# Two attention heads stacked into the two row halves of the array, with twelve smaller transfers per half

## The chip, the core and the metric

The program runs on one core of a Trainium2 chip. The metric is the device time of one execution in microseconds (us). The core's engines work beside each other and meet at semaphores: PE (TensorE, matrix products into the PSUM banks; PEld is its weight loads), DVE (VectorE), ACT (ScalarE), POOL (GpSimd) and SP (SyncE, which here issues all transfers).

## The reference

A tokenizer, an attention block and a mixture of experts come first, a second mixture comes last. In between stand eight transformer layers on 2 x 288 tokens of width 192, with 12 heads of 16; the change lies in them:

```python
def _msa(xn, qw, qb, kw, kb, vw, vb):
    xh = xn.reshape(xn.shape[0], xn.shape[1], H, DH)
    q = jnp.einsum('bshd,hed->bshe', xh, qw) + qb
    k = jnp.einsum('bshd,hed->bshe', xh, kw) + kb
    v = jnp.einsum('bshd,hed->bshe', xh, vw) + vb
    scores = jnp.einsum('bshe,bthe->bhst', q, k) / jnp.sqrt(jnp.float32(DH))
    attn = jax.nn.softmax(scores, axis=-1)
    out = jnp.einsum('bhst,bthd->bshd', attn, v)
    return out.reshape(xn.shape[0], xn.shape[1], D)
...
for l in range(L):
    out = out + _msa(_layernorm(out, ln1_g[l], ln1_b[l]), qw[l], qb[l], kw[l], kb[l], vw[l], vb[l])
    h = _layernorm(out, ln2_g[l], ln2_b[l])
    h = jax.nn.gelu(h @ w1[l].T + b1[l], approximate=False)
    out = out + (h @ w2[l].T + b2[l])
```

## The kernel before

**How the layers are staged.** Each layer handles the two batch entries b = 0, 1 in two halves. `half(s, b, n, mlp_of, project_of)` runs the attention of one entry and, between its steps, the MLP and then the next projection of the other entry. There are 16 halves: one opens the layers (`begin`, no MLP beside it), 14 run in the loop (`body`), one closes them (`end`, no projection beside it). Every engine walks the same order; what an engine has nothing to do for is skipped. No planner sets it.

**Stacked rows.** The scores need more than the one rounded pass of float32r, so q and k are split into a high and a low part, and three of the four products are summed by stacking them along the contraction: `qk_stack` has 128 partitions, and one head takes 3 x 16 = 48 of them (`PART_ROWS`, step 8). The other partitions hold zeros or, on the k side from partition 96, ones. Partition 127 on the q side later receives minus the row maximum, so that the second product gives scores with the maximum subtracted. SP's `stack` writes one head per 128 partitions: three transfers for each c (six heads), six in a half.

**The two products.** In the first 18 steps of a half, `row` (L1372) computes two heads' scores of 96 queries by 288 keys from partitions 0 to 126, and DVE's `row` (L1605) takes the negated maximum into `minus_max`. `shift` (L1383) turns these maxima by a product with the identity, ACT copies them and SP puts them into partition 127. In the next nine steps, `scores` (L1399) computes the shifted scores, keys by queries, in four products, ACT's `exps` (L1494) exponentiates, and `weigh` (L1413) multiplies by the values: four heads at once, each in its own 32 columns of the array.

**What stands between them.** Beside the row steps PE runs the other entry's MLP: `up` (L687, two f32 products of 128 columns, each two passes) in steps 6 to 11, `down` (L1446, three f32 products of 96 columns, two passes each) from step 13. `shift` stands between rows 12 and 13, `turn_back` (L1420), `warm` (L1427) and `turn` (L1336) in steps 0, 3 and 4. Beside the exp steps it runs `turn` after step 1, `turn_back` in steps 3 and 6, `query` (L1349, six float32r products) in steps 3 and 4 and `values` (L1360) in steps 5 to 7. PE takes them strictly in this order.

**Before the layers.** POOL presets `qk_stack` and other tensors (L1531 to L1543) right after the reciprocal roots for the first mixture, while DVE normalizes that mixture's input (`xn`, L185).

**Tiles of the array.** The built program says for each product how the array is cut, as rows x columns. Before, all of `row` and `scores` are 128x128, and so are `up`, `down`, `query` and `values`; `weigh` is 128x32 at four column positions; `shift` is marked 128x32; the first attention's output projection (L687, a_proj_w) alternates 128x128 and 64x128.

Of the kernel before, what the change touches and what calls it, by code (L numbers as in the profile page):

```python
# [48 lines left out]
LAYERS, MLP, MLPC = 8, 768, 6  # L49
HALF = D // 2  # L50
GROUPS = HEADS // 2
PART_ROWS = (1, 5, 2)
PART_STEP = 8
SHIFT_ROW = 127
QUADS = 3

E2, H2, H2C = 8, 768, 6
# [19 lines left out]
def build(nc, a, out):  # L77
# [8 lines left out]
    with ctx:  # L86
# [568 lines left out]
        qk_w_parts = rb("qk_w_parts", [128, 2, 2, 2 * HALF], F32R)  # L655
        qk_parts = rb("qk_parts", [HALF, 2, 4, TOK], F32R)

        qk_stack = rb("qk_stack", [128, B, HEADS, 2, TOK], F32R)
        minus_max = rb("minus_max", [TILE, NT, HEADS], F32R)
        shift_rows = rb("shift_rows", [HEADS // 2, 2, TOK], F32R)  # L660
        probs = rb("probs", [128, 4, 2, TOK])
        v_ext = rb("v_ext", [128, TILES, HEADS, 32])
# [442 lines left out]

        ROWS = NT * GROUPS
        QK_UNITS = 4
        PARTS = 3
        STEPS = QUADS * NT
        UNITS = 2 * STEPS  # L1110

# [166 lines left out]
        def layers_sync_loop(sp):  # L1278
            class Sync(Steps):
                def stack(self, b, n, c):  # L1280
                    heads = slice(c * HEADS // 2, (c + 1) * HEADS // 2)
                    picks = (slice(0, 3, 2), slice(0, 4, 3), slice(1, 3))
                    for part, pick in enumerate(picks):
                        if part == 0:
                            sp.wait_ge(hi_ready[b], n * QK_UNITS + 2 * c + 2)
                        if part == 1:
                            sp.wait_ge(lo_ready[b], n * QK_UNITS + 2 * c + 2)
                        sp.dma_start(qk_stack[PART_ROWS[part]:128:PART_STEP, b, heads, :, :].bitcast(F32),
                                     qk_parts[:, c, pick, :].bitcast(F32)).then_inc(stacked[b][c], 16)

                def shift(self, b, n, c):
                    sp.wait_ge(shift_copied[b], 2 * n + c + 1)
                    sp.dma_start(qk_stack[SHIFT_ROW:SHIFT_ROW + 1, b, c * HEADS // 2:(c + 1) * HEADS // 2, 0, :].bitcast(F32),
                                 shift_rows[:, c, :].bitcast(F32)).then_inc(shift_in[b][c], 16)

                def load_project(self, n):
                    sp.wait_ge(v_done[1], n * NT + NT)
                    load_qkv(sp, n + 1)
                    sp.wait_ge(v_ready[1], n * NT + NT)
                    load_project_vectors(sp, n + 1)  # L1300

                def load_mlp(self, n):
                    sp.wait_ge(up_done1[1], n * MLPC + MLPC)
                    load_w1(sp, n + 1)
                    sp.wait_ge(gelu_ready[1], n * MLPC + MLPC)
                    sp.wait_ge(r_biased[1], n + 1)
                    load_mlp_vectors(sp, n + 1)
                    sp.wait_ge(down_done1[1], n * NT + NT)
                    load_w2(sp, n + 1)

            s = Sync()
            begin(s)
            with sp.Fori(0, LAYERS - 1) as n:
                body(s, n)
            end(s)
            n = LAYERS - 1
            sp.wait_ge(up_done1[1], n * MLPC + MLPC)
            load_w1(sp, n + 1)
            sp.wait_ge(down_done1[1], n * NT + NT)
            load_w2(sp, n + 1)  # L1320
            sp.dma_start(w1[64:128, 1, :], a["w1_b"][n + 1]).then_inc(w1_in, 16)
            with sp.Fori(0, E2 - 1) as e:
                sp.wait_ge(w_lo, e * 2 + 2 * E1 + 1)
                load_w1(sp, e + LAYERS + 1)
                sp.dma_start(w1[64:128, 1, :], one("w1_b", e + LAYERS + 1)).then_inc(w1_in, 16)
                sp.wait_ge(w_lo, e * 2 + 2 * E1 + 2)
                load_w2(sp, e + LAYERS + 1)

        def layers_tensor(pe):
            class Tensor(Steps):  # L1330
# [34 lines left out]
                def row(self, b, n, u):  # L1365
                    g, j = divmod(u, NT)
                    if u % (ROWS // 2) == 0:
                        pe.wait_ge(stacked[b][2 * u // ROWS], (n + 1) * PARTS * 16)
                    if u >= 2:
                        pe.wait_ge(row_taken[b], n * ROWS + u - 1)  # L1370
                    for r in range(2):
                        last = nc.tensor.matmul(bank[0:TILE, 2 * (u % 2) + r, 0:TOK],  # L1372
                                                qk_stack[0:SHIFT_ROW, b, 2 * g + r, 0, j * TILE:(j + 1) * TILE],
                                                qk_stack[0:SHIFT_ROW, b, 2 * g + r, 1, :],
                                                start=True, stop=True)
                    last.then_inc(row_scores[b], 1)

                def shift(self, b, n, c):
                    pe.wait_ge(row_taken[b], n * ROWS + (c + 1) * ROWS // 2)
                    if c == 1:  # L1380
                        pe.wait_ge(shift_copied[b], 2 * n + 1)
                    for j in range(NT):
                        last = nc.tensor.matmul(bank[0:HEADS // 2, 5, j * TILE:(j + 1) * TILE], minus_max[:, j, c * HEADS // 2:(c + 1) * HEADS // 2],  # L1383
                                                ident_r[:, :], start=True, stop=True)
                    last.then_inc(shift_turned[b], 1)

                def scores(self, b, n, k):
                    quad, t = divmod(k, NT)
                    for h in range(2):
# [7 lines left out]
                            pe.wait_ge(probs_ready[b], n * UNITS + u - 1)  # L1397
                        for r in range(2):
                            last = nc.tensor.matmul(bank[0:TILE, 2 * (u % 2) + r, 0:TOK],  # L1399
                                                    qk_stack[:, b, 2 * g + r, 1, t * TILE:(t + 1) * TILE],  # L1400
                                                    qk_stack[:, b, 2 * g + r, 0, :],
                                                    start=True, stop=True)
                        last.then_inc(scores_done[b], 1)

# [44 lines left out]
                        last.then_inc(down_done1[b], 1)  # L1449

            s = Tensor()
            pe.wait_ge(presets, 4)
            begin(s)
            with pe.Fori(0, LAYERS - 1) as n:
                body(s, n)
# [2 lines left out]
        def layers_scalar(act):  # L1458
# [45 lines left out]
                        nc.scalar.activation(table_carrier[:, :], eps5[0:1, 0:1], ACT.Exp)  # L1504

            s = Scalar()
            act.wait_ge(presets, 4)
            begin(s)
            with act.Fori(0, LAYERS - 1) as n:
                body(s, n)  # L1510
# [2 lines left out]
        def layers_pool(pool):  # L1513
# [18 lines left out]
            nc.gpsimd.memset(v_ext[:, :, :, DH:DH + 1], 1.0)  # L1532
            nc.gpsimd.memset(qk_stack[:, :, :, 0, :].bitcast(F32), 0.0).then_inc(presets, 1)
            pool.wait_ge(presets, 1)
            nc.gpsimd.memset(qk_stack[:, :, :, 1, :].bitcast(F32), 0.0).then_inc(presets, 1)
            pool.wait_ge(presets, 2)
            nc.gpsimd.memset(qk_stack[96:128, :, :, 1, :].bitcast(F32), 1.0).then_inc(presets, 1)
            pool.wait_ge(presets, 3)
            nc.gpsimd.memset(l_qkv_w[HALF:128, :, :], 0.0)
            nc.gpsimd.memset(pT[HALF:128, :, :], 0.0)  # L1540
            nc.gpsimd.memset(pT_parts[HALF:128, :, :, :].bitcast(F32), 0.0)
            nc.gpsimd.memset(probs[TILE:128, :, :, :], 0.0)
            nc.gpsimd.memset(v_ext[TILE:128, :, :, :], 0.0).then_inc(presets, 1)  # L1543
            pool.wait_ge(presets, 4)
            norm_rstd(pool, NORM_R, eps5, NORM_R)
            s = Pool()
            begin(s)
# [4 lines left out]
        def layers_vector(dve):  # L1552
            class Vector(Steps):
# [48 lines left out]
                def row(self, b, n, u):  # L1602
                    g, j = divmod(u, NT)
                    dve.wait_ge(row_scores[b], n * ROWS + u + 1)
                    nc.vector.tensor_reduce(minus_max[:, j, 2 * g:2 * g + 2], bank[0:TILE, 2 * (u % 2):2 * (u % 2) + 2, 0:TOK],  # L1605
                                            AX.X, ALU.max, negate=True).then_inc(row_taken[b], 1)

                def collect(self, b, n, o):
# [459 lines left out]
```

## Time and profile before

| | |
|---|---|
| time, median of 3 runs | 1231.79 us (1231.46 to 1232.13) |
| the profiled execution | 1231.48 us, its span 1229.8 us |
| the layers, from the first norm to the last add | about 328 to 1024 us of the span |
| PE busy | 1051.8 us, 86% of the span |
| the chain that ended last, by engine | PE 73%, DVE 14%, ACT 6%, the rest under 6% each |
| DVE, ACT busy | 748.7 us (61%), 531.7 us (43%) |

Busy shares are means over stages with different limits. The chain that ended last is more to the point: it is followed back from the last instruction, at each step to what released it.

### The profile page before, as it was taken

To read this page: it belongs to the slowest core of one execution; us is meant where nothing else is said; L and a number is where in the kernel's file an instruction comes from. 1 tells how busy PE (TensorE), PEld (TensorE's weight loads), DVE (VectorE), ACT (ScalarE), POOL (GpSimd) and SP (SyncE) were. 2 spreads that over 40 slices of the span, in tenths; PEclk is the share of its full clock that TensorE was granted. 3 is DMA by queue.
4 is the path that set the end of the run, shared out by engine and by line. 5 is a ranking of instruction groups with operands and counts; after the bars stand their busy time and mean duration, and the time that the engine had idled before them with its cause. 6 is when DMAs were issued, how large, how long until landed. Compare 5 with 4: busy or idle time off the path is not lost.

```text
span 1229.8 us, 20963 instructions
## 1 busy us (share of the span) xinstructions
PE 1051.8 (86%) x7384; PEld 820.3 (67%) x7384; DVE 748.7 (61%) x1758; ACT 531.7 (43%) x934; POOL 102.4 (8%) x144
## 2 busy tenths in 40 slices
PE   5887836999589899999999999999999975399998
PEld 2665516989547566667766676667667745299998
DVE  0765358666666657666666666666666624655664
ACT  0452102544224554455455545553554442065663
POOL 2001045000000101010100010010101000000000
PEclk9898756999859999999999999999999986599999
DMA  9200001222012121131031021301310302022230
GB/s 339 61 1 1 1 0 36 71 70 70 8 36 55 44 51 45 43 94 41 3 94 44 26 68 43 94 12 32 94 44 0 85 1 71 1 65 70 64 90 14
DMA packets 36126, 64.06 MB, mean 52 GB/s; under 512 B 7000, under 2 KB 22080, under 8 KB 35328
## 3 DMA queue, kind: packets, MB, share of 16 engines
q1 hardware_dynamic: 36096, 63.68, 18.5%
q8 instruction: 17, 0.28, 0.1%
q14 instruction: 13, 0.11, 0.0%
HBM read 41.77 MB, written 0.44 MB: 34 GB/s over the span
## 4 chain that ended last, share of the span: by engine, by line
PE 73%; DVE 14%; ACT 6%; issue 5%; DMA 1%; POOL 1%; ACTq 0%; SPq 0%; POOLq 0%; DVEq 0%
PE bank L687 11%; PE bank L856 10%; PE bank L1446 8%; PE bank L1399 7%; PE bank L1413 6%; PE bank L1762 6%; PE bank L1372 5%; PE bank L911 3%; ACT probs L1494 3%; PE bank L1349 2%; PE bank L1336 2%; DVE minus_max L1605 2%; DVE xn L185 2%; PE bank L1420 2%; PE bank L329 1%
## 5 line engine op out<-in xcount | busy, mean ns | idle before, releaser
L1605 DVE TENSOR_REDUCE minus_max<-bank 96x2 fp32r<-96x576 f32 x288 | 211.8, 749 | 71.6 <-PE bank L1372 69.3
L1494 ACT ACTIVATE probs<-bank 96x576 f32<-96x576 f32 x288 | 170.4, 642 | 59.1 <-PE bank L1399 55.0
L1372 PE MATMUL bank<-qk_stack 127*96 127x288 f32 x576 | 163.8, 371 | 9.3 <-DVE minus_max L1605 7.0
L1399 PE MATMUL bank<-qk_stack 128*96 128x288 f32 x576 | 121.5, 323 | 24.1 <-ACT probs L1494 23.1
L1399 PEld LDWEIGHTS bank<-qk_stack 128*96 128x96 f32 x576 | 74.8, 164 | 84.8 <-ACT probs L1494 77.2
L687 PE MATMUL bank<-xT,w 128*128 128x288 f32 x384 | 113.3, 420 | 6.7 <-ACT xT L1467 6.7
L1372 PEld LDWEIGHTS bank<-qk_stack 127*96 127x96 f32 x576 | 86.5, 169 | 47.6 <-DVE minus_max L1605 27.4
L1446 PE MATMUL bank<-w,hidT 128*96 128x192 f32 x576 | 110.1, 328 | 0.7 <-ACT hidT L1501 0.7
L1413 PE MATMUL bank<-probs,v_ext 128*32 128x288 f32 x1152 | 100.7, 422 | 2.2 <-ACT probs L1494 0.4
L1446 PEld LDWEIGHTS bank<-w,hidT 128*96 128x96 f32 x576 | 89.1, 162 | 3.9 <-issue 2.8
L687 PEld LDWEIGHTS bank<-xT,w 128*128 128x128 f32 x384 | 69.4, 196 | 22.8 <-issue 6.9
L1501 ACT ACTIVATE hidT<-bank,m_cols 128x288 f32<-128x288 f32 x96 | 48.1, 501 | 83.4 <-PE bank L687 83.4
L1762 PE MATMUL bank<-down_parts,hid_parts 128*96 128x192 f32 x576 | 80.4, 255 | 3.0 <-DVE hid_low L1849 2.8
L1762 PEld LDWEIGHTS bank<-down_parts,hid_parts 128*96 128x96 f32 x576 | 72.8, 162 | 5.8 <-DVE hid_low L1849 5.7
L1762 PE MATMUL bank<-down_parts,hid_low 128*96 128x192 f32 x288 | 72.8, 253 | 0.0
L1467 ACT ACTIVATE xT<-bank,m_cols 128x288 f32<-128x288 f32 (+1 forms) x32 | 17.1, 583 | 98.3 <-PE bank L1336 98.3
L1519 POOL TENSOR_TENSOR veps<-mv,eps 128x3 f32<-128x3 f32 x32 | 6.2, 195 | 605.4 <-DVE mv L1560 605.4
L856 PE MATMUL bank<-xA_parts,up_parts 128*128 128x288 f32 x288 | 55.7, 303 | 0.0
L856 PE MATMUL bank<-xA_parts,gate_up_parts 128*128 128x288 f32 x288 | 55.6, 302 | 0.0
L911 PE MATMUL bank<-down_parts,hid_parts 128*96 128x192 f32 x432 | 44.3, 257 | 9.1 <-DVE hid_parts L989 8.5
L1487 ACT ACTIVATE shift_rows<-bank 6x288 fp32r<-6x288 f32 x32 | 12.6, 392 | 89.0 <-PE bank L1383 89.0
L911 PEld LDWEIGHTS bank<-down_parts,hid_parts 128*96 128x96 f32 x432 | 40.8, 162 | 12.0 <-DVE hid_parts L989 10.2
(267 smaller groups left out, 1830.0 us busy)
## 6 DMA issues: line engine op xcount, KB each, us to landing
qk_stack<-qk_parts SPq DMA_DIRECT2D x96, 216.0 KB, 3.6
w<-in_w SPq DMA_DIRECT2D x16, 576.0 KB, 4.5
w<-in_w_a SPq DMA_DIRECT2D x16, 384.0 KB, 4.1
w<-in_w_b SPq DMA_DIRECT2D x24, 192.0 KB, 3.9
patches<-in_patches SPq DMA_DIRECT2D x4, 1024.0 KB, 10.1
gate_up_w<-in_gate_up_a SPq DMA_DIRECT2D x8, 384.0 KB, 3.3
gate_up_w<-in_gate_up_b SPq DMA_DIRECT2D x16, 192.0 KB, 4.2
down_w<-in_down SPq DMA_DIRECT2D x8, 288.0 KB, 4.0
```

What stands on the lines that cost most here:

```text
L185: nc.vector.tensor_scalar(dst(i), src(i), mv[0:r, i, 0:1], rstd[0:r, i:i + 1], ALU.subtract, ALU.mult).then_inc(normed, 1)
L687: last = nc.tensor.matmul(out_ap, lhs(c), rhs(c), start=(c == 0), stop=(c == 1))
L856: last = nc.tensor.matmul(out_ap, w, x, start=(k == 0), stop=(k == len(passes) - 1))
L911: last = nc.tensor.matmul(bank[0:TILE, 6 + i % 2, 0:D], hid_parts[:, x * F1C + c, b, tokens], down_parts[:, w, c, :], start=(c == 0 and x ...
L1372: last = nc.tensor.matmul(bank[0:TILE, 2 * (u % 2) + r, 0:TOK], qk_stack[0:SHIFT_ROW, b, 2 * g + r, 0, j * TILE:(j + 1) * TILE], qk_stack[ ...
L1399: last = nc.tensor.matmul(bank[0:TILE, 2 * (u % 2) + r, 0:TOK], qk_stack[:, b, 2 * g + r, 1, t * TILE:(t + 1) * TILE], qk_stack[:, b, 2 * ...
L1413: last = nc.tensor.matmul(bank[32 * r:32 * r + 32, 4 + quad % 2, 0:TOK], v_ext[:, b * NT + t, 4 * quad + r, :], probs[:, (2 * k + r // 2) ...
L1446: last = nc.tensor.matmul(bank[0:TILE, SIDE + j % 2, 0:D], hidT[:, c, j * TILE:(j + 1) * TILE], w2[:, c, :], start=(c == 0), stop=(c == ML ...
L1494: nc.scalar.activation(probs[0:TILE, u % 4, :, :], bank[0:TILE, 2 * (u % 2):2 * (u % 2) + 2, 0:TOK], ACT.Exp, scale=float(DH) ** -0.5).the ...
L1501: nc.scalar.activation(hidT[:, m, :], bank[:, SIDE + m % 2, 0:TOK], ACT.Gelu, bias=m_cols[:, M_B1 + m:M_B1 + m + 1]).then_inc(gelu_ready[b ...
L1605: nc.vector.tensor_reduce(minus_max[:, j, 2 * g:2 * g + 2], bank[0:TILE, 2 * (u % 2):2 * (u % 2) + 2, 0:TOK], AX.X, ALU.max, negate=True). ...
L1762: last = nc.tensor.matmul(bank[0:TILE, TILE_BANKS[i], 0:D], x[:, c, b, tokens], down2_parts[:, w, c, :], start=(c == 0 and x is hid_parts ...
```

## The change

Two heads share the 128 partitions. The first of a pair lies in partitions 0 to 63, the second in 64 to 127, each with step 4 for its three parts and partition 63 or 127 for the shift; `qk_stack` is half as long. The two products of a `row` step and of each half of a `scores` step now read 63 or 64 partitions each. In the built program they are tiles of 64x128 at row positions 0 and 64, and everything else keeps its tile. `stack` issues six transfers of half the size for each c, `shift`'s row transfer writes two partitions, the presets of `qk_stack` are two of half the length where they were three, and `minus_max` is laid out for the new order of heads.

```diff
-PART_ROWS = (1, 5, 2)
-PART_STEP = 8
-SHIFT_ROW = 127
+PART_STEP = 4
+SHIFT_ROW = 63
...
-        qk_stack = rb("qk_stack", [128, B, HEADS, 2, TOK], F32R)
-        minus_max = rb("minus_max", [TILE, NT, HEADS], F32R)
+        qk_stack = rb("qk_stack", [128, B, HEADS // 2, 2, TOK], F32R)
+        minus_max = rb("minus_max", [TILE, NT, 2, 2, GROUPS // 2], F32R)
...
-        PARTS = 3
+        PARTS = 6
...
-                        sp.dma_start(qk_stack[PART_ROWS[part]:128:PART_STEP, b, heads, :, :].bitcast(F32),
-                                     qk_parts[:, c, pick, :].bitcast(F32)).then_inc(stacked[b][c], 16)
+                        for r in range(2):
+                            sp.dma_start(qk_stack[64 * r + part:64 * r + 64:PART_STEP, b, groups, :, :].bitcast(F32),
+                                         qk_parts[r:HALF:2, c, pick, :].bitcast(F32)).then_inc(stacked[b][c], 16)
...
-                    sp.dma_start(qk_stack[SHIFT_ROW:SHIFT_ROW + 1, b, c * HEADS // 2:(c + 1) * HEADS // 2, 0, :].bitcast(F32),
+                    sp.dma_start(qk_stack[SHIFT_ROW:128:64, b, c * GROUPS // 2:(c + 1) * GROUPS // 2, 0, :].bitcast(F32),
...
-                                                qk_stack[0:SHIFT_ROW, b, 2 * g + r, 0, j * TILE:(j + 1) * TILE],
-                                                qk_stack[0:SHIFT_ROW, b, 2 * g + r, 1, :],
+                                                qk_stack[64 * r:64 * r + SHIFT_ROW, b, g, 0, j * TILE:(j + 1) * TILE],
+                                                qk_stack[64 * r:64 * r + SHIFT_ROW, b, g, 1, :],
...
-                                                    qk_stack[:, b, 2 * g + r, 1, t * TILE:(t + 1) * TILE],
-                                                    qk_stack[:, b, 2 * g + r, 0, :],
+                                                    qk_stack[64 * r:64 * r + 64, b, g, 1, t * TILE:(t + 1) * TILE],
+                                                    qk_stack[64 * r:64 * r + 64, b, g, 0, :],
...
-            nc.gpsimd.memset(qk_stack[:, :, :, 1, :].bitcast(F32), 0.0).then_inc(presets, 1)
+            nc.gpsimd.memset(qk_stack[:, :, :, 1, :].bitcast(F32), 1.0).then_inc(presets, 1)
             pool.wait_ge(presets, 2)
-            nc.gpsimd.memset(qk_stack[96:128, :, :, 1, :].bitcast(F32), 1.0).then_inc(presets, 1)
-            pool.wait_ge(presets, 3)
...
-                    nc.vector.tensor_reduce(minus_max[:, j, 2 * g:2 * g + 2], bank[0:TILE, 2 * (u % 2):2 * (u % 2) + 2, 0:TOK],
+                    nc.vector.tensor_reduce(minus_max[:, j, g // 3, :, g % 3], bank[0:TILE, 2 * (u % 2):2 * (u % 2) + 2, 0:TOK],
```

On SP, at the end of the loop's second half, the second c's three transfers stand ahead of the next layer's MLP weights (`w`; ISA rows set registers). Before:

```order
L1288 DMA qk_stack<-qk_parts 16x12x288 x2
L1288 DMA qk_stack<-qk_parts 16x6x576
L1303 ISA
L1254 ISA
L1254 DMA w<-in_w_a 128x768
L1255 ISA
L1255 DMA w<-in_w_b 64x768
```

After:

```order
L1288 DMA qk_stack<-qk_parts 16x6x288 x4
L1288 DMA qk_stack<-qk_parts 16x3x576 x2
L1303 ISA
L1253 ISA
L1253 DMA w<-in_w_a 128x768
L1254 ISA
L1254 DMA w<-in_w_b 64x768
```

With the first c's, six issues more stand ahead of the weights. On PE no product moves. The last `up`, the rows 12 and 13, `shift` and the first `down` of a half read in the changed program (L686 is L687 of before; an f32 product is one product here and two passes in the trace):

```order
L686 MATMUL bank<-xT,w 128x288 x2
L1372 MATMUL bank<-qk_stack 96x288 x2
L1383 MATMUL bank<-ident_r,minus_max 6x96 x3
L1372 MATMUL bank<-qk_stack 96x288 x2
L1446 MATMUL bank<-w,hidT 96x192 x3
L1372 MATMUL bank<-qk_stack 96x288 x2
```

Every L1372 here is now a pair of 64x128 tiles between products that are not.

## Rows read from the trace of the kernel before

**Rows 1.** Chain of waits, row steps of one half: start us, us, what.
```profile
677.68 1.21 PE bank L687 x4
678.89 0.27 PE bank L1372 x2
679.15 0.97 PE bank L687 x4
...
685.34 0.14 PE bank L1383 x3
...
686.95 0.26 PE bank L1372 x2
687.21 0.98 PE bank L1446 x6
```

**Rows 2.** Chain of waits, exp steps of the same half.
```profile
659.59 0.78 PE bank L1349 x6
660.38 0.62 PE bank L1413 x8
661.00 0.70 PE bank L1399 x4
```

**Rows 3.** Two stretches: us, busy by engine, granted PE clock, DMA share, GB/s.
```profile
153.60:157.10 3.50, 3.50 (x9) 1.57 (x8) 0.35 (x1) 2.35 (x3) 0.00 (x0) 0.50 0.00 0
364.30:927.00 562.70, 519.99 (x3734) 376.20 (x3732) 367.45 (x878) 284.98 (x523) 47.70 (x68) 1.00 0.20 51
```

**Rows 4.** Timeline of POOL ahead of the layers: start us, us, instruction.
```profile
175.85 5.88 POOL L1533 MEMSET qk_stack<- 128x6912 f32 x1
187.71 5.85 POOL L1537 MEMSET qk_stack<- 32x6912 f32 x1
195.89 2.13 POOL L1542 MEMSET probs<- 32x2304 f32 x1
```

**Rows 5.** Chain of waits, the normalization just before.
```profile
168.61 1.83 DVE m_in L185 x6
```

**Rows 6.** Timeline of DVE beside the presets.
```profile
174.91 21.14 DVE L185 TENSOR_SCALAR xn<-m_in,mv,rstd 96x192 f32<-96x192 f32 x6 [1.71 <-POOL rstd L178]
```

**Rows 7.** Timeline, weight loads of the first attention's output projection.
```profile
154.48 0.39 PEld L687 LDWEIGHTS bank<-a_proj_w,a_attT 64*96 64x96 f32 x2 [0.49 <-issue]
155.37 0.39 PEld L687 LDWEIGHTS bank<-a_proj_w,a_attT 128*96 128x96 f32 x2 [0.49 <-issue]
```

**Rows 8.** Chain of waits, twelve f32 passes of 192 columns in one tile.
```profile
1071.77 4.15 PE bank L1738 x12
```

**Rows 9.** Timeline, weight loads around a shift step.
```profile
643.00 0.41 PEld L1372 LDWEIGHTS bank<-qk_stack 127*96 127x96 f32 x2
643.38 0.27 PEld L1383 LDWEIGHTS bank<-ident_r,minus_max 96*6 96x6 f32 x3
```

**Rows 10.** Timelines of SP, PE and ACT in one half.
```profile
619.41 4.47 SPq L1288 DMA_DIRECT2D qk_stack<-qk_parts  x6
625.98 0.38 SPq L1269 DMA_DIRECT2D m_row<-in_m_row  x1
627.87 0.51 PE L1372 MATMUL bank<-qk_stack 127*96 127x288 f32 x2
634.86 1.07 ACT L1467 ACTIVATE xT<-bank,m_cols 128x288 f32<-128x288 f32 x2 [6.15 <-PE bank L1336]
```

**Rows 11.** Chain of waits, the first half of all.
```profile
337.25 3.60 DMA qk_stack<-qk_parts
340.89 0.81 PE bank L1372 x2
341.72 0.76 DVE minus_max L1605
```

**Rows 12.** Chain of waits, the one slow stretch in the loop.
```profile
927.45 2.26 PE bank L687 x4
930.19 1.36 PE bank L687 x4
```

More of the change, by code:

```diff
@@ L1280, in stack @@
                 def stack(self, b, n, c):
-                    heads = slice(c * HEADS // 2, (c + 1) * HEADS // 2)
+                    groups = slice(c * GROUPS // 2, (c + 1) * GROUPS // 2)
                     picks = (slice(0, 3, 2), slice(0, 4, 3), slice(1, 3))
@@ L1382, in shift @@
                     for j in range(NT):
-                        last = nc.tensor.matmul(bank[0:HEADS // 2, 5, j * TILE:(j + 1) * TILE], minus_max[:, j, c * HEADS // 2:(c + 1) * HEADS // 2],
+                        last = nc.tensor.matmul(bank[0:HEADS // 2, 5, j * TILE:(j + 1) * TILE], minus_max[:, j, c, :, :].rearrange("p r g -> p (r g)"),
                                                 ident_r[:, :], start=True, stop=True)
@@ L1451, in layers_tensor @@
             s = Tensor()
-            pe.wait_ge(presets, 4)
+            pe.wait_ge(presets, 3)
             begin(s)
@@ L1506, in layers_scalar @@
             s = Scalar()
-            act.wait_ge(presets, 4)
+            act.wait_ge(presets, 3)
             begin(s)
@@ L1543, in layers_pool @@
             nc.gpsimd.memset(v_ext[TILE:128, :, :, :], 0.0).then_inc(presets, 1)
-            pool.wait_ge(presets, 4)
+            pool.wait_ge(presets, 3)
             norm_rstd(pool, NORM_R, eps5, NORM_R)
```

## The prediction

> **What bounds the kernel now.** I read the chain that ended last first, because PE's 86% is a mean over unlike stages. Inside the layers the chain alternates between two kinds of stretch. In the row steps with an MLP beside them it runs on PE alone: a pair of row products takes 0.27 us, an up 0.97, the next pair 0.27, and a down 0.98, without a break from step 6 to the end of the half [rows 1]. DVE's maximum takes about 0.76 us [rows 11], less than the 1.24 us of a pair and an up, so DVE waits there and PE sets the pace. In the second half of the exp steps the chain again follows PE: six query products 0.78 us, a weigh 0.62, four score products 0.70 [rows 2]. Next I looked at the granted clock: it is 1.00 (2.4 GHz) over the whole loop up to 927 us, and 0.50 (1.2 GHz) in the first attention block [rows 3]. Then I looked for what POOL's presets hold up ahead of the layers [rows 4 to 6], and for any place where the array's tiles change shape, since that is what the change does most often [rows 7 to 9].
>
> **The presets.** The two big presets of `qk_stack` take 5.88 us each and the third 5.85, each over 6912 elements per partition [rows 4]. Beside them six normalizations on DVE take 21.14 us [rows 6], where six of the same shape took 1.83 just before [rows 5]: each one ends with a preset. PE and the mixture wait for them. The change leaves two presets of 3456 elements; by proportion 2.94 us each. So these end at 175.85 + 5.9 = 181.8 instead of 187.71 + 5.85 = 193.6. Two normalizations are used up by the two presets; the other four then fall beside the four smaller presets, which today last from 193.6 to 195.89 + 2.13 = 198.0, or 4.5 us. The six end at 186.3 to 186.5 instead of 174.91 + 21.14 = 196.05. That is **-9.5 us** (-5.9 if only the missing third preset counted, -11.8 if the last normalization slipped in ahead of its preset). What is late next is the PE work of the same stage, which merely moves with it.
>
> **A pair of products.** Six float32r products of 288 columns in a row take 0.78 us, 0.13 each [rows 2]; today's pair costs two of them, 0.27 [rows 1]. Do two row tiles run at once? No row shows it for rows of the array, but weigh shows it for columns: its eight passes of 288 columns take 0.62 us, while four passes of the same length take 0.97 in up [rows 1, 2]. I take the pair at 0.13 and keep 0.26 as the upper bound.
>
> **The change of tile.** Nowhere today does a float32r product of 64 rows stand, so its price comes from neighbours. In the first attention's projection 64-row and 128-row products alternate, two f32 passes of 192 columns each, and at every change the weight loader sits idle for 0.49 us; the period is 155.37 - 154.48 = 0.89 us [rows 7]. Twelve such passes without a change of tile take 4.15 us, 0.35 each at most [rows 8]. So a change cost at least 0.89 - 0.70 = 0.19 us there, at half clock [rows 3]. At full clock the scores after a weigh, which is in 32-column tiles, take 0.70 us for four products of 0.13, leaving 0.18 [rows 2]. Both prices contain the end of the old products and a weight load that nothing hides any more. Against them stands one row: around the shift step the loader passes from 127x96 to 96x6 weights without a stop, though the program marks the latter 128x32, and its three products take 0.14 [rows 1, 9]. That step is float32r like the new pairs, so zero is the lower bound. I take 0.18: the new pairs change the rows, as the projection does, and the weights of the second head can only lie in the lower half of the rows.
>
> The Trainium skill, "TensorEngine Tiling (Array Packing)", section "Tiling Modes", says that changing the tiling mode drains TensorE, and that tiles of one mode load and multiply independently. Rows 7 agree with the first half, rows 9 do not; rows 2 agree with the second half for columns. By the first sentence the sum is the forecast below, without it the rival of free changes.
>
> **Row steps with an MLP beside them (15 halves).** Up: today 0.27 + 0.97 = 1.24 per step. Then: change 0.18, pair 0.13, change back 0.18, up 0.97. Up's weights have 128 columns where those behind the 0.18 have 96, a third more; at most 0.06, I add 0.03. Sum 1.49, +0.25, in five steps: +1.25. The first up is not counted, since PE waits for ACT there. Down: 0.26 + 0.98 = 1.24 today [rows 1]; then 0.18 + 0.13 + 0.18 + 0.98 = 1.47, +0.23, in four steps: +0.9. Rows 12 and 13 with the shift between them: the pairs save 0.28, and up to three changes come in at 0.1 to 0.18; but today the first down also waits for ACT's gelu, so I take +0.2. Together **+2.35 us per half**. In steps 0 to 5 DVE sets the pace; turn_back and warm get changes that mostly lie under PE's waits, +0.05.
>
> **Exp steps (15 halves with a projection).** Where scores stand between two weighs, both sides already pay for a change, and four products become two: -0.26. But up to step 2 the norm, apply and turn chain on DVE decides, so nothing is gained. In steps 3 to 7 turn_back, query or values follow the scores without a change today; that costs 0.18. Step 3, where the second pair of scores waits for an exponential: -0.13 + 0.18 = +0.05. Steps 4 and 5: -0.08 each. Step 6: the turn_back waits for DVE's copy, 0. Step 7: the chain goes on through the first pair to ACT, -0.13. Together **-0.25 us**.
>
> Per half +2.35 + 0.05 - 0.25 = +2.15, times 15: **+32 us**.
>
> **Transfers.** Six issues took 4.47 us, 0.66 each counting waits [rows 10]. The three more of the first c end about 2 us later than today's 619.41 + 3 x 0.66 = 621.4; landing took 3.60 us behind the last issue [rows 11], so the data are there by 627.0, against a first row at 627.87 [rows 10]. The cover is nearly 1 us, more since each transfer is half as long; without it each late us would cost one per half. Behind the second c, SP's weights move by 4 us: `m_row`, issued at 625.98, would then land at about 633.6, and ACT reads these vectors from 634.86 [rows 10]. Nothing there, then. In the first half of all nothing covers the transfers: +1.5 us. There the row steps run at half clock in single file, product 0.81 and maximum 0.76 [rows 11]; a pair shorter by 0.24 at that clock gives back about 2 us in nine rounds. The last half's exp steps, which have no projection beside them, gain about 1. These three: **-1.5 us**.
>
> **Sum.** Against the profiled execution of 1231.48 us (span 1229.8 and 1.7 around it; the median of the runs is 0.3 above): 1231.5 - 9.5 + 32 - 1.5 = 1252.5. I forecast **1252 us**, 1.7% slower.
>
> **Rivals.**
> 1. *Changes of tile are free for float32r* (for it: rows 9; against it: rows 2, where weigh to scores, float32r too, costs 0.18). Then 11 pairs of the row steps save 0.13 each and the exp steps 0.65, 2.1 us per half, times 15 is 31.5: 1231.5 - 9.5 - 31.5 - 1.5 = **1189**. The Trainium skill, "TensorEngine Tiling (Array Packing)", section "Overview", gives up to twofold for a contraction of at most 64, which would be this case; no run shows it yet for rows.
> 2. *The pair does not become two tiles at all*: two products one after the other, no change of tile, as the shift step's mark seems to be ignored [rows 9]. Only the presets and the first half's transfers count: 1231.5 - 9.5 + 1.5 = **1223.5**. This one decides for "not slower": it holds if a change costs less than about 0.08, since each row step with MLP has two and the presets give 9.5 / 15 = 0.6 per half.
> 3. *Tiles change at a cost, but the pair still runs in single file*: 16 pairs on the path per half cost 0.13 more, 31 us: **1283**. Against it: rows 2.
> 4. *The clock falls more often.* After one DVE-bound start of a row stretch the clock fell once in the loop, and two ups took 2.26 and 1.36 us [rows 12] against 1.21 and 0.97 [rows 1], with the pair between them about 1.65 us lost. The changed kernel streams less there. If it fell in each of 13 more halves: 1252 + 21 = **1273**.
>
> **How the numbers follow.** Forecast 0.60; rival 1 0.12; rival 2 0.13; rival 3 0.06; rival 4 0.07; 0.02 elsewhere. The range runs from rival 2 with its bounds (1219) to rival 3 (1283) and leaves out rival 1 and the rest, about 0.15. A measurement of this kernel tells 0.2% (2.5 us) from no change: faster holds rivals 1 and 2 and a little, 0.26; same 0.04; slower 0.70.
>
> **What would show it.** Right: the mixture's six normalizations near 11.6 us; the weight loader idle ahead of each L1372 and each L687 in steps 7 to 11, and 1.45 to 1.5 us per step; both products of a pair starting within hundredths of a us. Wrong: steps of 1.1 us (rival 1), of 1.24 (rival 2) or of 1.6 (rival 3); a granted clock of 0.50 inside the loop (rival 4); PE waiting for the transfers at row 0.

## The result and the profile after

| | before | after |
|---|---|---|
| time, median of 4 runs each | 1231.62 us | 1271.86 us (1270.51 to 1272.87) |
| ratio, 95% interval | | 1.0327 (1.0309 to 1.0345) |
| span of the profiled execution | 1229.8 us | 1271.1 us |
| mean granted clock | 0.92 | 0.898 |

The change costs 3.3%; 1252 was forecast. The starts of the first row product of each half cut the two spans into four pieces:

| piece | before | after | difference |
|---|---|---|---|
| to the first row product of the first half | 340.9 | 332.4 | -8.5 |
| first half of all | 37.1 | 36.2 | -0.9 |
| the next 14 halves | 584.6 | 633.7 | +49.2 |
| last half and all that follows | 267.2 | 268.8 | +1.6 |

So the excess lies in the loop. A profile page's second part gives the first hint. It cuts the span into 40 slices and gives TensorE's granted clock of each in tenths of full speed. Before, it stood at 9 (90% or more) in every slice of the loop, the 13th to the 32nd:

```profile
PEclk9898756999859999999999999999999986599999
```

After, slices at 7 and 8 stand in the loop. From the page of the changed kernel:

```profile
span 1271.1 us, 21058 instructions
...
PE 1083.7 (85%) x7384; PEld 762.4 (60%) x7384; DVE 741.3 (58%) x1758; ACT 531.8 (42%) x934; POOL 90.7 (7%) x143
...
PEclk9898758999589989988999988999979997589999
```

The stretches of the windows view say how much, answering to [rows 3] (us; busy time and count of PE, PEld, DVE, ACT and POOL; granted clock, DMA share, GB/s). First the 14 halves of the kernel before, and the last of them alone, the one of [rows 12]:

```profile
377.99:962.55 584.56, 540.84 (x3854) 392.65 (x3851) 379.61 (x903) 294.01 (x540) 49.09 (x70) 1.00 0.20 50
...
919.18:962.55 43.37, 40.12 (x279) 29.11 (x276) 26.86 (x64) 20.84 (x39) 3.51 (x5) 0.96 0.17 43
```

Then the same 14 halves of the changed kernel, and three single halves of them:

```profile
368.60:1002.32 633.72, 574.74 (x3854) 343.47 (x3850) 381.85 (x903) 294.14 (x540) 48.98 (x70) 0.94 0.16 45
...
640.56:683.94 43.38, 39.00 (x280) 23.44 (x276) 27.46 (x65) 21.14 (x40) 3.49 (x5) 1.00 0.23 67
683.94:728.73 44.79, 40.26 (x281) 24.20 (x277) 26.93 (x64) 20.78 (x39) 3.51 (x5) 0.96 0.10 30
728.73:778.22 49.49, 46.33 (x280) 27.10 (x277) 27.72 (x65) 21.28 (x40) 3.49 (x5) 0.83 0.22 61
```

There are three kinds of half; in a fall the granted clock drops from 1.00 (2.4 GHz) to 0.50 (1.2 GHz) for some us. In five of the 14 the clock stays at 1.00 and they take 43.2 to 43.4 us, 43.28 in the mean; six take 44.7 to 44.9 (0.96 in the one shown), and three 49.5 (0.83). Before, 13 of the 14 took 41.63 us in the mean, and the last 43.37. The loop's +49.2 therefore has two parts: 14 x (43.28 - 41.63) = **+23.1 us** at full clock, and the rest, **+26.1 us**, from the clock's falls.

The chain of waits of an undisturbed half (start us, us, what) answers to [rows 1]:

```profile
650.26 1.17 PE bank L686 x4
651.43 0.30 PE bank L1372 x2
651.73 1.17 PE bank L686 x4
...
657.60 0.23 PE bank L1383 x3
657.83 0.30 PE bank L1372 x2
658.13 1.15 PE bank L1446 x6
```

A step with an up takes 1.47 us instead of 1.24, one with a down 1.45. Even the shift step, 0.14 in [rows 1], now costs 0.23: a change of tile stands on either side of it. The half's second shift step, between two downs, still takes 0.14 (665.07). The timelines of PE and of its weight loads show where it goes:

```profile
651.36 0.37 PE L1372 MATMUL bank<-qk_stack 63*96 63x288 f32 x2
651.66 0.51 PE L686 MATMUL bank<-xT,w 128*128 128x288 f32 x1
```

```profile
651.35 0.16 PEld L1372 LDWEIGHTS bank<-qk_stack 63*96 63x96 f32 x2 [0.39 <-DVE minus_max L1603]
651.65 0.30 PEld L686 LDWEIGHTS bank<-xT,w 128*128 128x128 f32 x2
```

Both products of a pair and both their weight loads lie on top of each other: two take 0.37 us together, and one alone takes as long in the page's groups (384 ns in the mean). But the loader sits idle for 0.39 us ahead of the pair, with no second load beside the running up. The Trainium skill, "TensorEngine Tiling (Array Packing)", section "Tiling Modes", says that changing the tiling mode drains TensorE while tiles of one mode work in parallel; for rows these two fences agree with both halves.

A half in which the clock falls, once more by the chain of waits:

```profile
688.39 1.31 DVE minus_max L1603 x2
689.70 0.32 DVE xn L1564
690.02 0.04 issue
690.06 0.98 PE bank L1336 x6
...
691.04 1.07 ACT xT L1467 x2
...
692.25 2.12 PE bank L686 x4
694.37 0.48 PE bank L1372 x2
694.86 1.66 PE bank L686 x4
```

Two ups take 2.12 and 1.66 us, much as in [rows 12]. Ahead of them TensorE had waited for VectorE and ScalarE. Four of the six halves of 44.7 to 44.9 us fall here; the other two fall in the exp steps alone, behind waits for ScalarE's exponentials. The halves of 49.5 us fall in both places, and each place costs them 3.0 to 3.1 us. The second place in one of them:

```profile
764.64 0.63 ACT probs L1494
765.27 0.04 issue
765.32 1.09 PE bank L1399 x4
766.41 0.80 PE bank L1420 x3
767.21 1.44 PE bank L1349 x6
768.65 1.12 PE bank L1413 x8
```

A query step takes 1.44 there (0.80 undisturbed) and a weigh 1.12 (0.62).

Ahead of the layers, the timelines of DVE and POOL answer to [rows 4, 6]:

```profile
175.38 11.54 DVE L184 TENSOR_SCALAR xn<-m_in,mv,rstd 96x192 f32<-96x192 f32 x6 [1.72 <-POOL rstd L177]
```

```profile
176.32 3.00 POOL L1533 MEMSET qk_stack<- 128x3456 f32 x1
179.38 2.98 POOL L1535 MEMSET qk_stack<- 128x3456 f32 x1
```

And SP's timeline in a loop half, to [rows 10], where the first row product now starts at 640.56:

```profile
632.34 7.63 SPq L1288 DMA_DIRECT2D qk_stack<-qk_parts  x12
```

The first six, which that row needs, had landed by 637.83 and the last one by 641.63, well ahead of row 9 (652.9). Behind them the MLP's vector `m_row` landed 1.1 to 1.6 us before ACT read it, in every such half of the changed kernel; before, 2.8 to 5.0 us.

### The profile page after: what moved, and what is told of

Same layout as the page of the kernel before. It is cut to its first block, busy times and chain, and to the rows that moved or that the text cites. A ratio compares the mean times of both kernels' runs of the same rounds, so it can differ in the third digit from the quotient of the medians.

```text
span 1271.1 us, 21058 instructions
## 1 busy us (share of the span) xinstructions
PE 1083.7 (85%) x7384; PEld 762.4 (60%) x7384; DVE 741.3 (58%) x1758; ACT 531.8 (42%) x934; POOL 90.7 (7%) x143
## 4 chain that ended last, share of the span: by engine, by line
PE 69%; DVE 15%; ACT 7%; issue 6%; DMA 1%; POOL 1%; ACTq 0%; SPq 0%; POOLq 0%; DVEq 0%
PE bank L686 12%; PE bank L855 9%; PE bank L1446 8%; PE bank L1760 5%; PE bank L1413 5%; PE bank L1372 5%; ACT probs L1494 4%; PE bank L1399 3%; PE bank L910 3%; DVE minus_max L1603 2%; PE bank L1336 2%; PE bank L1420 2%; PE bank L1349 2%; PE bank L328 1%; DVE oT L1608 1%
## 5 line engine op out<-in xcount | busy, mean ns | idle before, releaser
L686 PE MATMUL bank<-xT,w 128*128 128x288 f32 x384 | 133.4, 478 | 8.7 <-ACT xT L1467 8.7
L1372 PE MATMUL bank<-qk_stack 63*96 63x288 f32 x576 | 109.3, 384 | 13.7 <-DVE minus_max L1603 11.5
L1446 PE MATMUL bank<-w,hidT 128*96 128x192 f32 x576 | 114.6, 337 | 0.7 <-ACT hidT L1501 0.7
L1399 PE MATMUL bank<-qk_stack 64*96 64x288 f32 x576 | 88.3, 363 | 29.3 <-ACT probs L1494 29.2
L1413 PE MATMUL bank<-probs,v_ext 128*32 128x288 f32 x1152 | 107.2, 446 | 1.9 <-ACT probs L1494 0.5
L1372 PEld LDWEIGHTS bank<-qk_stack 63*96 63x96 f32 x576 | 47.7, 163 | 95.9 <-DVE minus_max L1603 66.2
L1399 PEld LDWEIGHTS bank<-qk_stack 64*96 64x96 f32 x576 | 41.7, 168 | 100.6 <-ACT probs L1494 81.8
L686 PEld LDWEIGHTS bank<-xT,w 128*128 128x128 f32 x384 | 74.0, 213 | 38.0 <-issue 10.0
L1760 PEld LDWEIGHTS bank<-down_parts,hid_parts 128*96 128x96 f32 x576 | 72.8, 162 | 5.8 <-DVE hid_low L1847 5.7
L1590 DVE SCALAR_TENSOR_TENSOR qk_parts<-bank,p_cols,qk_parts 96x288 fp32r<-96x288 f32 x64 | 30.7, 510 | 32.4 <-ACT qk_parts L1482 32.4
```

Source lines behind the costliest of these rows:

```text
L686: last = nc.tensor.matmul(out_ap, lhs(c), rhs(c), start=(c == 0), stop=(c == 1))
L1413: last = nc.tensor.matmul(bank[32 * r:32 * r + 32, 4 + quad % 2, 0:TOK], v_ext[:, b * NT + t, 4 * quad + r, :], probs[:, (2 * k + r // 2) ...
L1446: last = nc.tensor.matmul(bank[0:TILE, SIDE + j % 2, 0:D], hidT[:, c, j * TILE:(j + 1) * TILE], w2[:, c, :], start=(c == 0), stop=(c == ML ...
L1590: nc.vector.scalar_tensor_tensor(qk_parts[:, c, lo, :], bank[0:HALF, SIDE + which, 0:TOK], p_cols[0:HALF, P_BQ + u:P_BQ + u + 1], qk_parts ...
L1760: last = nc.tensor.matmul(bank[0:TILE, TILE_BANKS[i], 0:D], x[:, c, b, tokens], down2_parts[:, w, c, :], start=(c == 0 and x is hid_parts ...
```

## The experiments

The theory after the result: the tile changes cost 1.65 us in every half, as a drain on TensorE's path; and the thinner streaming at two places, where TensorE waits for another engine, lets the clock fall. Rivals: the falls belong to the tile changes in the row steps whatever stands in the waits, or the time goes to the transfers. Times are medians; ratios are to the kernel before on the same chip (1231 to 1232 us).

**Filling the waits of the changed kernel (filled).**

```diff
+                def fill(self, what, b, n, count):
...
+                    for k in range(count):
+                        nc.tensor.matmul(bank[:, SIDE if what == "rows" else 5, 0:128], ident[:, :], ones[:, :], start=True, stop=True)
...
+                if mlp_of is not None and u == 2:
+                    s.fill("rows", b, n, 3)
                 s.row(b, n, u)
+                if mlp_of is not None and u == UP_AT:
+                    s.fill("up", o, mlp_of, 2)
...
+                        s.fill("rows", b, n, 3)
                         s.turn(o, mlp_of, 1)
...
             s.scores(b, n, 0)
+            s.fill("exps", b, n, 2)
...
                 s.weigh(b, n, k)
+                if project_of is not None and k == QUERY_AT - 1:
+                    s.fill("exps", b, n, 4)
```

> The changed kernel with 14 more f32 products of 128 columns per half (0.21 us each, like the ten of the warm step) put where TensorE waits for VectorE or ScalarE: three ahead of row 2, three ahead of the turn, two ahead of the first up, two behind the first scores, four behind the third weigh. Theory (the falls of the granted clock come from too little streaming in those waits, and they cost about 25 us of the changed kernel's excess): the granted clock stays at 1.00 in the loop, all halves take 43.2 to 43.4 us, total 1245 to 1252. Rival 1 (the falls come with the tile changes of the row steps themselves, whatever stands in the waits): falls stay, 1270 or more. Rival 2 (the falls are a symptom, the time goes elsewhere): the clock stays up and the time doesn't move.

Measured: 1244.55 us, ratio 1.0109 (1.0092 to 1.0125), 27 us below the changed kernel. Its profiled execution, at 1241.0, is the shortest of four. The windows view over the loop, and one half of it:

```profile
361.00:960.00 599.00, 583.97 (x4182) 370.98 (x4179) 376.13 (x893) 287.24 (x527) 49.08 (x70) 1.00 0.16 47
...
625.30:668.70 43.40, 42.23 (x307) 26.80 (x303) 27.44 (x65) 21.17 (x40) 3.50 (x5) 1.00 0.23 67
```

More work on TensorE makes the kernel shorter. All tile changes are still there, the clock stays up, and the halves take 43.2 to 43.4 us (one 43.7, where ACT waits 0.3 for `m_row`). So the changes as such don't bring the falls, and streaming in the waits takes them away; rivals 1 and 2 fall. Which of the five places matter was not separated.

**Only the scores tiled (rows_whole).**

```diff
-                                                qk_stack[64 * r:64 * r + SHIFT_ROW, b, g, 0, j * TILE:(j + 1) * TILE],
-                                                qk_stack[64 * r:64 * r + SHIFT_ROW, b, g, 1, :],
+                                                qk_stack[0:127, b, g, 0, j * TILE:(j + 1) * TILE],
+                                                qk_stack[0:127, b, g, 1, :],
```

> The changed kernel, but the row products contract over 127 rows of the array as before (they then mix two heads, so the maxima are of the wrong thing); only the scores are in 64-row tiles. Theory: a row step with an MLP goes back from 1.47 to 1.24 us and the row stretch of a half from 23.0 to 21.1; the exp stretch keeps its gain of 0.28 per half. 1231.5 - 8.5 ahead of the first row - 4 = 1219 if the clock stays up; up to 1231 if the falls in the exp stretch come from the tiled scores alone (they cost some 12 us in the changed kernel). Rival (the price is not that of the rows' tile changes but of the stacking transfers or the new layout): the row stretch stays at 23 us and the time above 1250.

Measured: 1229.2 us, ratio 0.9983 (0.9969 to 0.9996); the profiled execution, at 1223.9, was the shortest of ten. From the chain of waits, and two halves of the windows view:

```profile
589.38 0.97 PE bank L686 x4
590.36 0.27 PE bank L1372 x2
```

```profile
579.60:620.80 41.20, 37.20 (x279) 25.73 (x275) 26.87 (x64) 20.83 (x39) 3.52 (x5) 1.00 0.11 33
620.80:664.30 43.50, 40.48 (x279) 27.40 (x275) 27.48 (x65) 21.16 (x40) 3.51 (x5) 0.92 0.24 67
```

The row step is back at 1.24 us, so the price was that of the rows' changes. Undisturbed halves take 41.2 us: tiled scores give 0.43 us per half. The clock still falls in four of the 14 halves, near the start of the row stretch and in the exp steps, with the row steps as they were before. So it doesn't take row tiles in the row steps for it to fall.

**Only the rows tiled (scores_whole).**

```diff
-                                                    qk_stack[64 * r:64 * r + 64, b, g, 1, t * TILE:(t + 1) * TILE],
-                                                    qk_stack[64 * r:64 * r + 64, b, g, 0, :],
+                                                    qk_stack[:, b, g, 1, t * TILE:(t + 1) * TILE],
+                                                    qk_stack[:, b, g, 0, :],
```

> The changed kernel, but the scores contract over all 128 rows as before (they mix two heads, so the probabilities are wrong); only the row products are in 64-row tiles. Theory: the row stretch stays at 23.0 us (+1.93 per half against before), the exp stretch goes back to about 20.5 us; falls of the clock stay near the start of the row stretch and go from the exp stretch: 1231.5 - 8.5 + 15 x 1.95 + 10 to 15 for the falls = 1262 to 1267. If the falls in the exp stretch stay, they follow from the row steps before them or from the phase of the half: 1272 to 1277. Rival (tiled scores cost, too): below 1255.

Measured: 1272.1 us, ratio 1.0331 (1.0314 to 1.0348), as long as the whole change; its profiled execution, at 1265.8, was the shortest of five. An undisturbed half there takes 43.7 us, +2.1 against before:

```profile
637.40:681.10 43.70, 40.25 (x279) 25.65 (x275) 27.44 (x65) 21.14 (x40) 3.50 (x5) 1.00 0.23 66
```

In that execution falls stand near the row stretch's start only, in six of the 14 halves. The other four runs, at 1271.8 to 1273.1, lie 4.8 us or more over the range given for that case and at the low end of the one given for falls that stay in the exp steps. They have a lower granted clock (0.910 against 0.916) and no trace, so where they fell is open. The two halves of the change add up: +2.1 for the rows and -0.43 for the scores are +1.67, against 1.65 measured.

**Only the twelve transfers (parts12).**

```diff
-        PARTS = 3
+        PARTS = 6
...
-                        sp.dma_start(qk_stack[PART_ROWS[part]:128:PART_STEP, b, heads, :, :].bitcast(F32),
-                                     qk_parts[:, c, pick, :].bitcast(F32)).then_inc(stacked[b][c], 16)
+                        for r in range(2):
+                            sp.dma_start(qk_stack[64 * r + PART_ROWS[part]:64 * r + 64:PART_STEP, b, heads, :, :].bitcast(F32),
+                                         qk_parts[HALF // 2 * r:HALF // 2 * (r + 1), c, pick, :].bitcast(F32)).then_inc(stacked[b][c], 16)
```

> The kernel before, with each stacking transfer cut into its lower and upper 64 rows: twelve of half the size per half instead of six, and nothing else. Theory (the transfers are covered in the loop and cost at most 1 us in the first half): 1231 to 1233, halves of 41.54 and 41.7 us. Rival (the sync queue's longer stretch makes row 0 or the MLP's vectors late): TensorE waits at row 0 of each half, 1 to 3 us each, 1245 to 1275.

Measured: 1239.34 us, ratio 1.0052 (1.0032 to 1.0072), more than expected. The first row product of a half waits for no transfer in the loop, and undisturbed halves take 41.5 to 41.8 us, as before. The first row product of all starts 1.5 us later (342.4). Most of the rest lies in three halves in which the clock falls, 43.3 to 44.4 us, and in the last half, whose row steps fall too (1.7 us):

```profile
421.40:463.20 41.80, 38.43 (x279) 27.98 (x275) 26.86 (x64) 20.91 (x39) 3.51 (x5) 1.00 0.11 31
463.20:507.60 44.40, 40.25 (x279) 29.06 (x275) 27.38 (x65) 21.10 (x40) 3.48 (x5) 0.96 0.27 67
```

In the second of these two halves the chain of waits runs through the MLP's vector, which SP issues behind the stacking transfers:

```profile
465.88 5.45 DMA m_row<-in_m_row
```

ACT waits 1.1 us for it here, 0.2 in the second half that falls, and up to 0.2 in three others. So twelve transfers are not quite free in this kernel: the cover of `m_row` is used up. The row stretch itself, with the same products in the same order, falls in one half of the kernel before and in four here: the kernel before stands close to the edge. In two of the four a wait for `m_row` stands ahead of the first up; what picks the other two was not tried.

**The pair in one row half (one_half).**

```diff
-                                                qk_stack[64 * r:64 * r + SHIFT_ROW, b, g, 0, j * TILE:(j + 1) * TILE],
-                                                qk_stack[64 * r:64 * r + SHIFT_ROW, b, g, 1, :],
+                                                qk_stack[0:SHIFT_ROW, b, g, 0, j * TILE:(j + 1) * TILE],
+                                                qk_stack[0:SHIFT_ROW, b, g, 1, :],
```

(and the scores' rows likewise, `0:64`)

> The changed kernel, but both products of a pair (rows and scores) read the upper rows of the stack, 0 to 63, so both use the same row half of the array (the second head's values are the first's): the tile changes stay, the pair can't run side by side. Theory (a pair side by side is 0.12 us shorter): a row step with an MLP goes from 1.47 to 1.59 us, the row stretch of a half from 23.0 to about 24.3, the exp stretch grows by 0.5 to 1 us; halves without a fall 45.1 to 45.6 instead of 43.3. Total 1272 + 15 x 2 = 1302 if the clock falls as often, 1277 to 1285 if the longer streaming keeps it up. Rival (the two row halves share something and gain nothing side by side): 1.47 us per step, no longer than 1272.

Measured: 1322.22 us, ratio 1.0729 (1.0669 to 1.0789). The chain of waits:

```profile
628.18 0.43 PE bank L1372 x2
628.61 1.17 PE bank L686 x4
```

A pair takes 0.43 us instead of 0.30, so two tiles side by side do save 0.13. The total is above the ranges given: the clock fell in 13 of the loop's 14 halves, which took 47.3 to 50.6 us; the one undisturbed half took 45.8, near the 45.1 to 45.6 expected. Products in single file in one row half did not keep the clock up; why is open.

**The kernel before without its warm products (no_warm).**

```diff
-        WARM = 10
+        WARM = 0
```

> The kernel before without its ten warm products per half (they write to a bank that nobody reads). No tile change is added. Theory (falls near the start of a row stretch come from thin streaming in the waits, not from 64-row tiles): the clock falls behind the waits of every or nearly every half, row stretches of 22.8 to 24.5 us instead of 21.04 to 21.24, total 1255 to 1275. Rival (the falls belong to the row tiles): one or two falls in the loop as before, 1230 to 1235.

Measured: 1255.88 us, ratio 1.0199 (1.0182 to 1.0216). The chain of waits at the start of one row stretch:

```profile
603.78 2.26 PE bank L687 x4
606.04 0.48 PE bank L1372 x2
606.52 1.76 PE bank L687 x4
608.28 0.26 PE bank L1372 x2
```

The signature of the changed kernel, without any row tile: every half of the loop falls, 42.4 to 44.0 us. The total is at the low end of the range: a fall here lengthened the row stretch by 0.8 to 2.3 us where 1.8 to 3.3 was expected. With the filled run this shows the clock's part from both sides. The Trainium skill, "TensorE: Matmul & The Clock Gate", section "A second HAM failure mode: psum-queue depth-cycling", reports a kernel whose short idles between groups of products made the clock go down and up; these runs agree.

**Presets: two instead of three (two_presets), and later (late_presets).** The first edit:

```diff
-            nc.gpsimd.memset(qk_stack[:, :, :, 1, :].bitcast(F32), 0.0).then_inc(presets, 1)
+            nc.gpsimd.memset(qk_stack[:, :, :, 1, :].bitcast(F32), 1.0).then_inc(presets, 1)
             pool.wait_ge(presets, 2)
-            nc.gpsimd.memset(qk_stack[96:128, :, :, 1, :].bitcast(F32), 1.0).then_inc(presets, 1)
-            pool.wait_ge(presets, 3)
```

(later waits on `presets` count one less.) The second keeps this and adds ahead of POOL's presets:

```diff
+            pool.wait_ge(normed, normed_base(NORM_R))
```

> The kernel before with two of its long presets instead of three (keys' rows preset to 1.0 at once; the queries' unused rows are zero, so the sums are the same). Theory: 5.85 us less on POOL, so the six normalizations end 5.9 us earlier and the first row product starts at 335 instead of 340.9; loop halves 41.54 and 41.7 us as before; 1226 if the clock falls in the loop as rarely as before, up to 1235 if the new phase brings three more falls of 1.6 to 2.9 us each (as with the twelve transfers in the kernel before). Rival (the third preset was covered): 1232.

> The kernel before with two long presets, and POOL waits for the mixture's six normalizations before it starts any preset. Theory (the normalizations are slow only because presets run beside them): the six normalizations take 1.8 to 2.5 us instead of 21.1, the first row product starts 15 to 19 us earlier than 340.9, total 1213 to 1217 without more falls of the clock, up to 1224 with three. Rival (the presets then slow VectorE's next operations, or hold the layers up, as much): 1226 or more.

Measured: 1229.15 us, ratio 0.9976 (0.9963 to 0.999), and 1215.84 us, ratio 0.987 (0.985 to 0.9891). The six normalizations with two presets:

```profile
174.23 17.31 DVE L185 TENSOR_SCALAR xn<-m_in,mv,rstd 96x192 f32<-96x192 f32 x6 [1.71 <-POOL rstd L178]
```

Dropping the third preset gives 3.8 us, not 5.9: the normalizations move up by one preset, and the last of them now stands beside a later one and takes 2.15 us. With the wait, the six take 1.83 us and the first row product starts at 324.9. So 19.3 us of [rows 6] were POOL's presets, and nothing behind them was slowed by as much: 16.0 of them reach the first row product.

**The kernel before with late presets and four more warm products (late_filled).** As above, and in each half with an MLP:

```diff
+                if mlp_of is not None and u == 2:
+                    s.fill(b, n, 2)
                 s.row(b, n, u)
...
+                        s.fill(b, n, 2)
                         s.turn(o, mlp_of, 1)
```

> As the run with late presets, and two more f32 products of 128 columns each ahead of row 2 and ahead of the turn in every half, where TensorE waits 0.44 and 0.48 us for VectorE in the kernel before. Theory (whether the clock falls in a row stretch hangs on the streaming in these waits): no fall in the loop, every half 41.5 to 41.8 us, total 1211 to 1217, the runs closer together than without the four products. Rival (falls follow from the phase alone, or the products delay rows): falls stay or the halves get longer, 1217 to 1230.

Measured: **1212.31 us**, ratio 0.9842 (0.982 to 0.9865): shorter than both kernels. Timeline of DVE and a window over the loop:

```profile
175.85 1.83 DVE L185 TENSOR_SCALAR xn<-m_in,mv,rstd 96x192 f32<-96x192 f32 x6 [1.72 <-POOL rstd L178]
```

```profile
362.00:945.00 583.00, 549.29 (x3963) 405.33 (x3963) 379.84 (x903) 293.97 (x540) 49.12 (x70) 1.00 0.20 50
```

No half falls any more; late_presets had two that did. The four products per half are worth 3.5 us.

**The row tiles under the same conditions (tiles_filled_late).** The filled kernel with the same wait ahead of the presets; against late_filled it also has 14 extra products per half instead of four.

> The changed kernel with the 14 extra products per half that kept its clock up (1244.6 us), and POOL's presets behind the mixture's six normalizations. Against the run with late presets and four extra products in the kernel before (1212.3 us) only the row tiles, with their layout and their transfers, differ. Theory (tile changes cost 1.6 to 1.7 us in every half and are paid whatever the clock does): normalizations 1.8 us instead of 11.6, 1244.6 - 9.5 = 1234 to 1236, halves 43.2 to 43.4 us, 22 to 25 us behind that run. Rival (with presets and clock put right the two shapes come out level): 1212 to 1218.

Measured: 1236.49 us, ratio 1.0038 (1.0024 to 1.0052), with halves of 43.2 to 43.4 us (one 43.8) and the clock at 1.00. With presets and clock put right in both, the row tiles still cost 24.2 us against late_filled, 23.7 of them in the loop's 14 halves.

## Why the prediction fell 20 us short

- **Presets:** right. Six normalizations in 11.54 us against 11.6 forecast, presets of 3.00 and 2.98 against 2.94. Only its lower bound, 5.9 us for the third preset alone, was off: 3.8 (two_presets).
- **The pair:** right. 0.13 less than in single file (one_half), the products on top of each other.
- **The change of tile:** right within 0.02 us. Row steps of 1.47 and 1.45 against 1.49 and 1.47. The shift row that seemed to speak for free changes [rows 9] did not carry over to row tiles.
- **Per half at full clock:** mis-sized. +2.40 was forecast for the row steps (2.35 and 0.05); scores_whole measured +2.1. Nine steps priced 0.02 too high make most of that. The exp steps were to give 0.25; rows_whole measured 0.43. A query step shows one reason: scores to query took 0.60 us before (660.93 to 661.53) and 0.43 after (675.71 to 676.14), -0.17 where the forecast had -0.08, since the first of the four products before already cost more than 0.13. Together 1.65 instead of 2.15: 15 x 0.5 = 7.5 us too much.
- **Transfers:** the three terms had -1.5. The cover in the loop held, with `m_row` landing 1.1 to 1.6 us ahead of its reader where the forecast had 1.3; parts12 shows how little that is. From the first issue to the first row product of all it took 5.6 us instead of 5.0, so 0.6 more rather than 1.5: the landing took 2.28 us instead of 3.60 [rows 11]. The first half's row steps became 2.3 shorter (14.71 to 12.45), near the 2 forecast. But its exp steps became 1.3 longer: the granted clock, at 0.50 there, came back to 1.00 only 28.9 us behind the first row product (361.3), not 23.3 (364.2 before), which the forecast had left out. So that half gained 0.9. In the last half the row steps grew by 2.0, and all that follows gave back 0.4, not 1.
- **The clock:** this step failed. The sum priced every product of the loop at a granted clock of 1.00, and kept the falls as rival 4, "the clock falls more often", at a chance of 0.07. They came in nine of 14 halves and cost 26.1 us net. The rival had the place near the first up right; its price for a fall there, 1.65, held in four halves (1.6), while in three others it was 3.1. It did not have the second place, the exp steps: five falls, 1.5 us where they stood alone and 3.0 where both places fell. That its 1273 is so near the measured time is luck: 13 more halves at 1.65 make 21 us where the falls cost 26, and the per-half price was 7.5 us too high. It is luck, too, that the range reaches up to the measured time, since its upper end came from rival 3, the pair in single file, and the pair did run side by side. The rival's evidence was in the profile: [rows 12] showed one fall in an unchanged row stretch, and the change takes streaming away on both sides of exactly those waits.

The pieces outside the loop came to -9.5 (-8.5, -0.9, and 1.6 less 1.65) against -11 forecast. 1252 - 7.5 + 26 + 1.5 is 1272.

## What to carry to other kernels

Two row tiles side by side saved 0.13 us a pair and the two changes of tile around it cost more than twice that. Here packing the array paid where two pairs follow each other and the neighbour changed the tile anyway (scores: -0.43 us per half), and lost where a single pair stands between whole products (rows: +2.1). When a change thins TensorE's streaming in a kernel that shows even one fall of the clock, price the falls in the main sum, and look at every wait of the loop, not only where a fall was seen. Dummy products in such waits were cheap here (14 per half took 27 us off the changed kernel), and work on POOL that nobody needs soon belongs behind VectorE's urgent work.

## What was not expected of the hardware

With both products in one row half the clock fell in more halves than with two (13 against nine of 14), although TensorE was busy for more of the time: 641.0 of 678.5 us in the loop against 574.7 of 633.7, and in halves without a fall 42.8 of 45.8 us against 39.0 of 43.4. And a POOL preset held a VectorE normalization of 0.37 us for as long as the preset lasted: 5.99 us beside presets of 5.86 and 5.85, and 6.93 beside one of 1.00 and the one of 5.88. The Trainium skill, "SBUF — State Buffer", section "SBUF: two separate sides", calls the port pair that the two share an exclusive lock rather than a split of bandwidth, and [rows 6] beside late_presets (21.14 and 1.83 us) agree.
